# Ready and other quarters taken in turn in layers 2 and 3, and two more quarters of layer 0's transposes kept

**Profile.** One profiled execution on the slowest core, in us unless ns is written; L12 is line 12 of the kernel. 1 busy time (PEld: TensorE's weight loads), 2 busy tenths in 40 slices (PEclk: granted clock), 3 DMA queues, 4 the chain that ended last, 5 costly groups with the idle time before them and its releaser, 6 DMA issues.

```text
span 1486.7 us, 22889 instructions
## 1 busy us (share of the span) xinstructions
PE 1299.8 (87%) x8326; PEld 1097.6 (74%) x8326; DVE 1173.1 (79%) x1993; ACT 1061.9 (71%) x1916; POOL 381.2 (26%) x887
## 2 busy tenths in 40 slices
PE   5377998999948998899899899999999999999991
PEld 3256776888838988888888888677778777777781
DVE  3879996688789999999999477677777776777772
ACT  3457777677658998899888557667666767776672
POOL 0101002000000101110110103655555534555445
PEclk9779999999968999999999999999999999999996
DMA  9999975788835444444444566565565575566630
GB/s 330 391 374 361 360 292 203 306 324 331 336 144 179 161 171 170 170 170 170 162 149 171 200 227 226 212 221 198 220 226 204 201 268 219 197 254 237 234 100 14
DMA packets 80144, 337.66 MB, mean 227 GB/s; under 512 B 3616, under 2 KB 12960, under 8 KB 73376
## 3 DMA queue, kind: packets, MB, share of 16 engines
q1 hardware_dynamic: 68752, 315.11, 57.0%
q10 hardware_dynamic: 11280, 21.11, 3.8%
HBM read 313.13 MB, written 23.07 MB: 226 GB/s over the span
## 4 chain that ended last, share of the span: by engine, by line
PE 41%; DVE 33%; POOL 12%; DMA 4%; issue 3%; ACT 3%; SPq 3%; POOLq 0%; ACTq 0%
PE TP L549 7%; PE TP L637 6%; POOL ps L1423 5%; DVE ring L1310 5%; DVE ring L1300 5%; PE OT L571 5%; DVE R L1306 4%; PE OT L573 4%; PE OT L572 4%; PE OT L660 3%; DMA ring<-in_adj_dram 3%; PE OT L661 3%; PE OT L662 3%; DVE lo L1148 3%; DVE e_beside L1310 2%
## 5 line engine op out<-in xcount | busy, mean ns | idle before, releaser
L698 PE MATMUL OT<-H,ET 128*128 128x128 f32 x2048 | 284.8, 283 | 41.2 <-ACT ET L976 39.9
L1148 DVE TENSOR_TENSOR lo<-TP,hi 128x512 fp32r<-128x512 f32 x352 | 238.7, 687 | 101.7 <-ACT hi L846 99.5
L698 PEld LDWEIGHTS OT<-H,ET 128*128 128x128 f32 x2048 | 250.7, 193 | 66.0 <-ACT ET L976 62.1
L846 ACT ACTIVATE hi<-TP 128x512 fp32r<-128x512 f32 x352 | 205.5, 595 | 127.5 <-PE TP L549 126.3
L1101 DVE TENSOR_TENSOR lo<-TP,hi 128x512 fp32r<-128x512 f32 x256 | 172.3, 687 | 66.1 <-ACT hi L776 63.7
L776 ACT ACTIVATE hi<-TP 128x512 fp32r<-128x512 f32 x256 | 151.6, 597 | 101.4 <-PE TP L637 92.1
L549 PE MATMUL TP<-idf,ring 128*128 128x128 f32 x1408 | 210.5, 272 | 0.0
L549 PEld LDWEIGHTS TP<-idf,ring 128*128 128x128 f32 x1408 | 174.9, 140 | 46.3
L637 PE MATMUL TP<-idf,ring 128*128 128x128 f32 x1024 | 158.5, 279 | 21.8 <-DMA ring<-in_adj_dram 21.8
L637 PEld LDWEIGHTS TP<-idf,ring 128*128 128x128 f32 x1024 | 131.8, 145 | 60.0 <-DMA ring<-in_adj_dram 16.6
L976 ACT ACTIVATE ET<-TP 128x512 f32<-128x512 f32 x256 | 143.1, 628 | 12.4 <-PE TP L683 12.4
(11 more groups left out here) (181 smaller groups left out, 2688.5 us busy)
## 6 DMA issues: line engine op xcount, KB each, us to landing
ring<-in_adj_dram SPq DMA_DIRECT2D x124, 2048.0 KB, 7.9
ring<-at_scratch SPq DMA_DIRECT2D x20, 2048.0 KB, 7.9
at_scratch<-ring ACTq DMA_DIRECT2D x20, 1024.0 KB, 7.7
ring<-in_adj_dram SPq DMA_DIRECT2D x4, 1024.0 KB, 7.6
H<-in_L_gnn_inlayer_dram SPq DMA_DIRECT2D x2, 1024.0 KB, 8.2
e_beside<-in_L_gnn_inlayer_dram SPq DMA_DIRECT2D x2, 1024.0 KB, 13.6
out_dram<-X SPq DMA_DIRECT2D x8, 256.0 KB, 6.5
W<-in_L_gnn_W_dram ACTq DMA_DIRECT2D x1, 128.0 KB, 4.0
```

What stands on the lines that cost most here:

```text
L698: mm = pe.matmul(OT[i // R4][:, r * P:(r + 1) * P], ET[:, g % BUFS, k, :], H[:, g * R4 + k, :], start=(g == 0 and k == 0), stop=(g == GROU ...
L846: act.activation(hi[:, n % BUFS, :].rearrange("p (r m) -> p r m", r=R4), src, ACT.Copy)\
L1148: dve.tensor_tensor(lo[:, n % BUFS, :].rearrange("p (r m) -> p r m", r=R4), src, hi[:, n % BUFS, :].bitcast(F32).rearrange("p (r m) -> p r ...
```

**Starting point.**

- time, median of 3 runs: 1490.99 us (1489.52 to 1492.05)
- the profiled execution: 1488.5 us, span 1486.7 us
- busy over the span: PE 1299.8, PEld 1097.6, DVE 1173.1, ACT 1061.9, POOL 381.2 us
- products of layers 2 and 3 (L571): first in the stretch 850 to 860 us, last in 1450 to 1460 us
- loads of a ready quarter (2 MB): 20 loads, median 7.9 us from issue to landing
- loads of other quarters (2 MB): 124 loads, median 7.9 us
- stores of half a ready quarter (1 MB): 20 stores, median 7.7 us
- a block's own products of layer 2 (L568): 962.08 to 963.01 us; its weights (L588) 967.71 to 968.60 us

**Computes.**

```python
def relu_ln(x): return jnp.maximum(_layernorm(x, axis=-1), 0.0)
# layer 0: symmetric normalisation of adj + I, then weight, bias, relu
h = relu_ln(x); x = x + relu(adj_norm @ (h @ W) + b)
# layer 1: attention, softmax over adj * (f1[:, None] + f2[None, :]), masked where adj is 0
h = relu_ln(x); x = x + coefs @ h
# layer 2: degree-normalised adj + I
h = relu_ln(x); x = x + relu((d[:, None] * (adj + I) * d[None, :]) @ h @ weight)
# layer 3: hyperbolic layer
g = relu_ln(x)
h = h_add(h_mul(g, embed), embed_bias)
neigh = exp_map_zero(adj @ log_map_zero(h))
x = x + h_add(h_mul(jnp.concatenate((g, neigh), axis=1), layer), layer_bias)
```

**Patch.** Two more quarters of layer 0, (3, 3) and (1, 2), are kept transposed: 12 quarters, 96 tiles, in place of 10 and 80. In layers 2 and 3, `grouped` puts one ready and one other quarter of a block into a group, and the steps alternate between them, tile by tile; what is left over forms groups of one quarter. Blocks 0 to 4 become two pairs each, blocks 5 and 6 a pair and two single quarters, block 7 four single ones; the first three quarters of blocks 0 and 1 of layer 3 are grouped together (two pairs, then two ready quarters singly). Waits and start/stop flags go by position in the new order. PACE2 goes from 1.1 to 1.04 and PACE3 from 1.05 to 0.95. STORED2 was empty, and its code goes.

```diff
--- before.py
+++ after.py
@@ -63,25 +63,42 @@
 for _o in range(BLOCKS):
     POST0.append(max(RUN_START[BELOW + _o + 1] - RUN_START[BELOW] + LAG + 4, POST0[-1] + POST0_STEPS if POST0 else 0))
 
-STORED0 = [(0, 0), (0, 2), (6, 3), (5, 3), (4, 2), (4, 3), (3, 2), (2, 1), (2, 3), (1, 1)]
-STORED2 = []
+STORED0 = [(0, 0), (0, 2), (6, 3), (5, 3), (4, 2), (4, 3), (3, 2), (3, 3), (2, 1), (2, 3), (1, 1), (1, 2)]
 KEPT0 = [r >= BELOW and (b, j // QT) in STORED0 for r, (b, j1, j2) in enumerate(RUNS) for j in range(j1, j2)]
 KEPT0_BEFORE = list(itertools.accumulate((int(k) for k in KEPT0), initial=0))
-SEQ = ([(1, s, c) for s in range(BLOCKS) for c in range(QUARTERS)]
-       + [(2, s, c) for s in range(2) for c in range(QUARTERS - 1)] + [(2, s, QUARTERS - 1) for s in range(2)]
-       + [(2, s, c) for s in range(2, BLOCKS) for c in range(QUARTERS)])
-
-
-def is_natural(p, s, c):
-
-    return (s, c) not in STORED0 and not (p == 2 and (s, c) in STORED2)
-
-
-WORK = [(p, s, QT * c + i, q, is_natural(p, s, c)) for q, (p, s, c) in enumerate(SEQ) for i in range(QT)]
+
+
+def grouped(p, quarters):
+
+    ready = [c for c in quarters if c[1:] in STORED0]
+    others = [c for c in quarters if c[1:] not in STORED0]
+    pairs = min(len(ready), len(others))
+    return ([[ready[i], others[i]] for i in range(pairs)] + [[c] for c in ready[pairs:]] + [[c] for c in others[pairs:]])
+
+
+def of_blocks(p, blocks, columns):
+
+    return [(p, s, c) for s in blocks for c in columns]
+
+
+TURNS = [g for s in range(BLOCKS) for g in grouped(1, of_blocks(1, [s], range(QUARTERS)))]
+TURNS += grouped(2, of_blocks(2, range(2), range(QUARTERS - 1))) + grouped(2, of_blocks(2, range(2), [QUARTERS - 1]))
+TURNS += [g for s in range(2, BLOCKS) for g in grouped(2, of_blocks(2, [s], range(QUARTERS)))]
+SEQ = [q for g in TURNS for q in g]
+
+
+def is_natural(s, c):
+
+    return (s, c) not in STORED0
+
+
+WORK = [(p, s, QT * c + i, SEQ.index((p, s, c)), is_natural(s, c)) for g in TURNS for i in range(QT) for p, s, c in g]
 NATURAL_BEFORE = list(itertools.accumulate((int(u[4]) for u in WORK), initial=0))
-KEPT = [p == 1 and (s, j // QT) in STORED2 for p, s, j, _, _ in WORK]
-KEPT_BEFORE = list(itertools.accumulate((int(k) for k in KEPT), initial=0))
-LAST_OF = {(p, s): n for n, (p, s, _, _, _) in enumerate(WORK)}
+FIRST_OF, LAST_OF, LAST_IN = {}, {}, {}
+for _n, (_p, _s, _, _q, _) in enumerate(WORK):
+    FIRST_OF.setdefault((_p, _s), _n)
+    LAST_OF[(_p, _s)] = LAST_IN[_q] = _n
+FEATURES_NEEDED = list(itertools.accumulate((p * BLOCKS + j // R4 + 1 for p, _, j, _, _ in WORK), max))
 BASE = []
 for _g in range(2 * BLOCKS):
     BASE.append(LAST_OF[(_g // BLOCKS + 1, _g % BLOCKS)] + 1)
@@ -95,7 +112,7 @@
     return math.ceil(us / pace)
 
 
-PACE2, PACE3 = 1.1, 1.05
+PACE2, PACE3 = 1.04, 0.95
 LOGS_US, LOG_MAP_US, MIX_US = 1.8, 7.2, 7.8
 TAKE_SUMS, WEIGH = LAG, LAG + 2
 TURN_H, EMBED_H, TAKE_PQ2, DOT2 = 18, 20, 22, 24
...
@@ -479,20 +491,17 @@
 
             def slot_free(q):
 
-                p, s, c = SEQ[q]
-                if p == 1 and (s, c) in STORED2:
-                    sp.wait_ge(at_stored[q % QUARTERS], 16 * STORED_AFTER[q])
-                elif is_natural(p, s, c):
-                    sp.wait_ge(turned, STEPS + NATURAL_BEFORE[(q + 1) * QT])
-                else:
-                    sp.wait_ge(lo_done, STEPS + (q + 1) * QT)
+                if WORK[LAST_IN[q]][4]:
+                    sp.wait_ge(turned, STEPS + NATURAL_BEFORE[LAST_IN[q] + 1])
+                else:
+                    sp.wait_ge(lo_done, STEPS + LAST_IN[q] + 1)
 
             for q, (p, s, c) in enumerate(SEQ):
                 if q < QUARTERS:
                     after_layer1(q)
                 else:
                     slot_free(q - QUARTERS)
-                if is_natural(p, s, c):
+                if is_natural(s, c):
                     sp.dma_start(quarter[q % QUARTERS], adj_d[s * ROWS:(s + 1) * ROWS, c * QCOLS:(c + 1) * QCOLS]
                                  .rearrange("(r p) m -> p r m", p=P)).then_inc(adj_in[q % QUARTERS], 16)
                 else:
@@ -541,10 +550,6 @@
                 i, m = j % QT, NATURAL_BEFORE[n]
                 if i == 0:
                     pe.wait_ge(adj_in[q % QUARTERS], 16 * IN_AFTER[q])
-                if m >= BUFS:
-                    before = NATURAL_BEFORE.index(m - BUFS + 1) - 1
-                    if KEPT[before]:
-                        pe.wait_ge(at_kept, KEPT0_BEFORE[-1] + KEPT_BEFORE[before] + 1)
                 for r in range(R4):
                     mm = pe.transpose(TP[m % BUFS][:, r * P:(r + 1) * P],
                                       quarter[q % QUARTERS][:, r, i * P:(i + 1) * P], idf[:, :])
@@ -554,23 +559,23 @@
                 p, s, j, _, _ = WORK[n]
                 e = s % 2
                 y_hi, y_lo = FEATURES[p]
-                if s == 0 and j % R4 == 0:
-                    pe.wait_ge(y_ready, p * BLOCKS + j // R4 + 1)
-                if j == 0:
+                if n == 0 or FEATURES_NEEDED[n] > FEATURES_NEEDED[n - 1]:
+                    pe.wait_ge(y_ready, FEATURES_NEEDED[n])
+                if n == FIRST_OF[(p, s)]:
                     if p == 1 and s < 2:
                         pe.wait_ge(l1_taken, BLOCKS - 1 + e)
                     else:
                         pe.wait_ge(oT_ready, s + (p * BLOCKS - 1))
                 pe.wait_ge(lo_done, STEPS + n + 1)
-                if p == 1 and j == TILES - 1:
+                if p == 1 and n == LAST_OF[(p, s)]:
                     for r in range(R4):
                         for y in FEATURES[p]:
                             pe.matmul(OT[e][:, r * P:(r + 1) * P], y[:, s * R4 + r, :], idr[:, :], start=False,
                                       stop=False, skip_group_check=True)
                 a_hi, a_lo = hi[:, n % BUFS, :], lo[:, n % BUFS, :]
-                pe.matmul(OT[e][:, :], y_hi[:, j, :], a_hi, start=(j == 0), stop=False)
+                pe.matmul(OT[e][:, :], y_hi[:, j, :], a_hi, start=(n == FIRST_OF[(p, s)]), stop=False)
                 pe.matmul(OT[e][:, :], y_hi[:, j, :], a_lo, start=False, stop=False)
-                pe.matmul(OT[e][:, :], y_lo[:, j, :], a_hi, start=False, stop=(j == TILES - 1)).then_inc(spent, 1)
+                pe.matmul(OT[e][:, :], y_lo[:, j, :], a_hi, start=False, stop=(n == LAST_OF[(p, s)])).then_inc(spent, 1)
 
             def weigh(p, s, e):
 
...
```

More of the change, by code:

```diff
@@ L342, in build @@
             STORED0_AFTER.append(uses[n % QUARTERS])
[L343 to L346, removed]
         def slot_of0(k):
@@ L847, in split_hi @@
                    .then_inc(hi_done, 1)
[L849 to L861, removed]
             def take_sums(p, s, e):
@@ L952, in gcn_passes @@
                         split_hi(n)
[L953 to L957, removed]
                     for g in range(2 * BLOCKS):
```

**Forecast.** TensorE was taken to set the pace in layers 2 and 3, with VectorE's and ScalarE's own work limiting ready steps. The sum was 1491 - 14 - 28 + 4 = 1453 us, between 1438 and 1472.

**Outcome.** The edit cost 0.83% of the run time.

The changed kernel takes 1502.88 us (median of 4 runs, 1501.03 to 1504.97) against 1490.97 us of the kernel before in the same rounds: a ratio of 1.0083, 95% interval 1.0066 to 1.0099. It is slower by 12 us, where 38 us of gain were forecast.

The account below looks back on a forecast made before the run.

Parts of the forecast that it names:

- the two more stored quarters: Layers 2 and 3: 32 steps become ready ones, each saving TensorE 0.43 us of transposes; -14 us.
- layer 0's cost: Layer 0: 16 more copies on ScalarE, which has room there, and four stores; +4 us.
- VectorE's own work was taken for the limit in ready steps: Layers 2 and 3: VectorE's 0.85 us a step, and ScalarE's work, keep runs of ready steps from reaching 0.70 us.
- time that mixing fills, -28 us: Layers 2 and 3: alternating ready and other steps brings back most of some 40 us of bubbles in ready steps; -28 us.
- 55 us of idle TensorE: Layers 2 and 3: 600 us measured against a 545 us bound leaves some 55 us of bubbles, about 40 in ready steps.
- the prediction's bound: TensorE in layers 2 and 3 before: 352 x 1.13 + 160 x 0.70 = 510 us, 545 us with blocks' ends.
- the blocks' ends: Layers 2 and 3: ends of blocks add about 35 us to TensorE's bound.
- The bound of 1.83 us for a pair: Layers 2 and 3: a mixed pair needs 1.83 us of TensorE, 0.92 a step, above VectorE's 0.85.
- a weaker miss: Between blocks: GpSimd's chain doesn't shrink with the steps and would keep back 10 to 15 us; no chance of its own.
- Loads arriving late: Pairs' two loads land one after the other, 18 us against 16.6 us of steps; about 1525 us; slower in all 0.04.

**Why the prediction was wrong.**

**The main cause.** The mixed order puts a VectorE subtraction with both operands in SBUF into every second step, and GpSimd's short instructions stretch beside it, from 0.21 to 0.55 us on average. The end-of-block work of layers 2 and 3 is a chain of such dependent instructions (52 and 39 a block), and VectorE waits for its results at fixed steps, in program order, before the next `lo`. With the subtraction's operand taken from PSUM in ready steps, at the same 687 ns and nothing else changed, the kernel took 1460.8 us in place of 1502.9 us; the same edit took the kernel before only from 1490.5 to 1476.9 us. With this hindrance the change cost 12 us; without it the change gains 16 us. So 28 us of the miss are the hindrance in excess of what it cost before.

**The account of the miss.** A gain of 38 us was forecast and a loss of 12 us came, 50 us apart. By the runs, 28 us of this are the hindrance. About 7 us are the two more stored quarters (10 us forecast with layer 0's cost, 2.7 us measured). About 19 us are missing from mixing even without the hindrance. Against this stand some 5 us that the new paces gain there. The shares come from differences of separate runs, so they are estimates, good to a few us.

**VectorE's own work was taken for the limit in ready steps, and its bubbles for time that mixing fills, -28 us: this step failed.** The prediction said that VectorE's and ScalarE's own work keep ready steps at their pace. For this it divided VectorE's busy time, with the work of the blocks' ends in it, by the steps (0.85 us). In the kernel before, an interval between products without transposes took 0.78 us in the median, less than 0.85, and 0.98 us only on average, with the gaps at blocks' ends. In the run of ready steps from 984 to 990 us VectorE itself stood idle before four of its `lo`, for 0.3 to 1.6 us, waiting for ScalarE's `hi`; whether ScalarE's own work was the limit there wasn't tested. Nor were there 55 us of idle TensorE to fill. Of the 580 us from 860 to 1440 us TensorE was busy 555 us before, so it stood idle for 25 us; in the changed kernel it was 35 us. The rest of the 55 us was work that the prediction's bound had priced too low: by the timeline the steps took 531 us where it counted 510, and the blocks' ends 43 us where it counted 35. (The ends of matmuls are modelled in the profile, so short stalls can hide in these.) The windows show the busy time. Their columns are stretch, us, busy us (and instructions) of PE, PEld, DVE, ACT and POOL, granted clock, DMA share, GB/s; first the kernel before, then the changed one:

```profile
860.00:1440.00 580.00, 555.05 (x3116) 447.24 (x3115) 420.58 (x854) 395.05 (x925) 283.94 (x757) 1.00 0.60 221
```

```profile
860.00:1440.00 580.00, 544.77 (x2922) 435.23 (x2921) 413.85 (x846) 389.77 (x913) 296.14 (x732) 0.98 0.57 220
```

The bound of 1.83 us for a pair of one ready and one other step was right in quiet stretches (1.85 at 994 to 998 us). But on average a mixed pair took 2.33 us, more than the 2.24 us of one step of each kind before, and still 2.15 us with the PSUM operand. With the tiles of the new kernel and equal paces, the order by itself cost about 4 us (1487.8 to 1491.5 us). Without the hindrance, at the old paces, it gave about 9 us: 1465.5 us against 1476.9 us, less the 2.7 us of the stored quarters. What keeps the other 19 of the 28 us back wasn't tested.

**The two more stored quarters saved -14 us: mis-sized.** Alone they moved the kernel from 1490.5 to 1487.8 us, and layers 2 and 3 from 599.0 to 596.5 us. The prediction took 0.43 us a step, the difference of undisturbed steps. On average an interval without transposes was only 0.28 us shorter than one with (0.98 against 1.26 us), which makes 9 us for 32 steps. That the measured gain is less still stays unexplained. Layer 0's part (+4 counted) can't be told from scatter: layer 2 began at 853.5 to 856.6 us in the three profiles with ten stored quarters and at 854.8 to 859.6 us in the seven with twelve.

**The paces were left out of the sum.** Nothing was counted for the new PACE2 and PACE3, yet putting the old ones back took the changed kernel from 1502.9 to 1491.5 us. They shift layer 2's late scaling from step 45 to 46 of a block, which is step 14 of the next, where VectorE also wants the next block's root. GpSimd makes the root after the scale, so VectorE waits twice in one step (1.21 and 0.93 us, at 982.96 and 984.58 us) and TensorE's hole opens. This costs only where the scale is late: with the PSUM operand the old paces gave 1465.5 against 1460.8 us, in the old order with the stored quarters the new paces gave 1486.2 against 1487.8. The wait for the root fits this: 5.6 us in the changed kernel, and not among its waits with the old paces. A kernel in which the step of the late scaling (LATE2) alone is moved wasn't run.

**The chain through GpSimd from block to block.** Leaving out 17 chained GpSimd instructions a block took 24 us off the changed kernel and 2 us off the one before. So the changed kernel waits for this chain where the one before didn't: 42 us a block in the middle of layer 2, where less than 38 us were enough with the PSUM operand. That root, maps, scale and root again form a closed loop that sets this time is the likely reading; it wasn't shown. The prediction named this chain as a weaker miss that would keep back 10 to 15 us; it saw that the chain doesn't shrink with the steps, and missed that it would grow.

**Loads arriving late, the way to slower that the prediction named first, didn't happen.** It feared that the two loads of a pair land one after the other, at 7.9 us each. They did land so, but faster: of two loads issued at 869.3 and 869.7 us the first landed after 7.9 us and the second after 12.6, and none in layers 2 and 3 took over 13.6 us. This was in time: no wait for a load stands among the waits of the changed kernel from 820 to 1450 us.

**What to carry to other kernels.**

Before interleaving two kinds of steps, look at what each kind does to the engines that are not the busiest. A chain of tiny GpSimd instructions is latency, and in this kernel a VectorE instruction with two SBUF operands stretched the links that began beside it. Ask of an engine's idle time whether it lacks work or waits for a latency; here balancing was no cure for the second kind. Count the idle time itself in the trace, and not as a measured time less a bound. And when steps get shorter, recompute not only at which step late work is scheduled but what it then coincides with in the next block.

**What was unexpected of the hardware.**

A GpSimd instruction of 0.20 us that begins within a VectorE subtraction of two SBUF operands lasts until just after its end (0.71 us at 977.83 us). The 29 powers that began within one took 1.27 us on average in place of 1.04. Of the 274 short instructions beside the same subtraction with one operand in PSUM none was over 0.4 us.

TensorE's clock fell behind some of the holes. In the changed kernel it was granted the lower of its two levels (1.2 GHz in place of 2.4) from 944.2 to 951.0 us, after TensorE had stood idle for 2.38 and 1.43 us with three matmuls between; the mean of the stretch 940 to 950 us is 0.71. In the block after it the same happened: behind the hole at 983 to 988 us a product took 0.63 us where it takes 0.40. From 860 to 1440 us the lower level was granted for 27 us in all in the changed kernel, for 16 us with the PSUM operand, for 3 us without the 17 GpSimd instructions, and never in the kernel before. By these durations the 27 us of lower clock cost at most 10 us (27 x (1 - 0.40 / 0.63), an estimate). The holes were there first, but a good part of what they cost may be this clock; no run separates it from the waiting.
